# Attention with its query blocks staggered by four steps, and the negated maxima turned into a row through DRAM

## The diff under test

Chunk c of the queries now runs four steps behind chunk c - 1, so one step holds up to four chunks at different keys, and the attention has 12 more steps, of which the first and last 12 are only partly filled. The maxima run 8 steps ahead. Every four maxima steps complete a unit (a chunk of 512 queries): it is negated, split on GpSimd, stored transposed to DRAM in single elements, and loaded from there as a row. Each chunk of `ps_o` is evicted by itself. The operands of head h + 1 are loaded in three parts, one behind each of the first three units of head h: k for the scores, k for the maxima, and the four q transfers.

```diff
-AHEAD = NT + 4
+CHUNK = L // BANK
+UQ = NT // CHUNK
+STAGGER = NT // CHUNK
+AHEAD = 8
 LEAD = 2
+N_UNIT = NH * CHUNK
+FULL = STAGGER * (CHUNK - 1)
+N_STEP = NH * NT + FULL
...
+    begin = FULL + LEAD
+    end = begin + loops * body
+
+    def active(n):
+        return [c for c in range(CHUNK) if 0 <= n - STAGGER * c < NH * NT]
+
+    def scores_before(n):
+        return sum(len(active(m)) for m in range(n))
...
+            def load(h, b, part):
+
+                at = slice(0, ROWS) if part == 0 else slice(MAX_AT, MAX_AT + ROWS)
+                if part < 2:
+                    k = scr["k"][bass.ds(h, 1)].rearrange("o e c t -> (o e c) t")
+                    sp.dma_start(k_op[b][at, :].bitcast(F32),
                                  k.rearrange("(o r) t -> o r t", o=1).to_broadcast([PARTS, PARTS * HD, L]))\
                       .then_inc(op_loaded[b], 16)
+                else:
+                    for base in (0, MAX_AT):
+                        for a in range(PARTS):
+                            q = scr["q"][bass.ds(h, 1), :, a:a + 1].rearrange("o e a t -> (o e) a t")
+                            to = base + PARTS * HD * a
+                            sp.dma_start(q_op[b][to:to + PARTS * HD, :].bitcast(F32), q.to_broadcast([HD, PARTS, L]))\
+                              .then_inc(op_loaded[b], 16)
+
+            def neg_rows(it, v, b, c):
+
+                u = it * units + v
+                sp.wait_ge(neg_ready, u + 1)
+                sp.dma_start(scr["neg"][v % 2].rearrange("a i q -> q a i"), neg_parts[:, :, :].bitcast(F32),
+                             allow_slow_non_contiguous=True)\
+                  .then_inc(neg_stored, 16)
+                sp.wait_ge(neg_stored, it * (16 * units) + 16 * (v + 1))
+                sp.dma_start(q_op[b][ROWS:ROWS + PARTS, BANK * c:BANK * (c + 1)].bitcast(F32),
+                             scr["neg"][v % 2].rearrange("a i q -> a (i q)")).then_inc(row_loaded[v % 2], 16)
+
+            def store(h, b, c):
+                sp.wait_ge(o_taken, h * CHUNK + (CHUNK + c + 1))
+                sp.dma_start(scr["o"][bass.ds(h, 1), :, BANK * c:BANK * c + BANK].rearrange("o e q -> (o e) q"),
+                             o_out[b][32 * c:32 * c + HD + 1, :]).then_inc(o_stored[b], 16)
+
+            def unit(it, v):
+
+                h, c = v // CHUNK, v % CHUNK
+                neg_rows(it, v, h % G, c)
+                if (w := v - STORE_LAG) >= 0:
+                    store(it * G + w // CHUNK, w // CHUNK % G, w % CHUNK)
+                if h >= 2 and c < 3:
+                    if c == 0:
+                        sp.wait_ge(score_ready, it * (units * NT) + (scores_before((h - 1) * NT + FULL)))
+                    if isinstance(it, int) and h + 1 >= NH:
+                        if h + 1 == NH and c == 0:
+                            sp.nop().then_inc(op_loaded[NH % G], 16 * N_LOAD)
+                    else:
+                        load(it * G + (h + 1), (h + 1) % G, c)
...
+            def split_neg(it, v):
+
+                u = it * units + v
+                pool.wait_ge(neg_max, u + 1)
+                if not (isinstance(it, int) and it == 0 and v == 0):
+                    pool.wait_ge(neg_stored, it * (16 * units) + 16 * v)
+                if not (isinstance(it, int) and it == 0 and v < 2):
+                    pool.wait_ge(row_loaded[v % 2], it * (8 * units) + 16 * (v // 2))
+                part = [neg_parts[:, i, :] for i in range(PARTS)]
+                pool.tensor_tensor(part[0], neg[:, :], zeros[:, :], ALU.add).then_inc(neg_chain, 1)
+                pool.wait_ge(neg_chain, u + 1)
+                pool.tensor_tensor(part[1], neg[:, :], part[0].bitcast(F32), ALU.subtract).then_inc(neg_ready, 1)
...
+            def exps(it, n, some=range(CHUNK)):
+
+                for i, c in enumerate(active(n)):
+                    if c in some:
+                        act.wait_ge(score_ready, it * (body * CHUNK) + (scores_before(n) + i + 1))
+                        if i == 0:
+                            act.wait_ge(pv_done, it * body + (n + 1))
+                        act.activation(prob[n % 3][:, BANK * c:BANK * (c + 1)], score_bank(scores_before(n) + i), ACT.Exp)\
+                           .then_inc(exp_done, 1)
+
+            def take_out(it, n):
+                for h, c in ended_group(n):
+                    at = slice(32 * c, 32 * c + 32)
+                    act.wait_ge(pv_done, it * body + (FREE_PROB + n + 1))
+                    act.wait_ge(o_stored[h % G], it * (16 * CHUNK) + (h // G + 1) * (16 * CHUNK))
+                    act.activation(o_out[h % G][at, :], ps_o[at, :], ACT.Copy).then_inc(o_taken, 1)
...
+            def negate(it, u):
+
+                first = isinstance(it, int) and u == 0
+                dve.wait_ge(max_done, it * (body * 2) + (FREE_MAX + (u + 1) * UQ * 2))
                 if not first:
+                    dve.wait_ge(neg_max, it * units + u)
+                    dve.wait_ge(neg_ready, it * units + u)
+                at = UQ * (u % CHUNK)
+                dve.tensor_reduce(neg[:, :], maxes[:, at:at + UQ, :], AX.X, ALU.max, negate=True).then_inc(neg_max, 1)
...
+            def score(it, n, i, c):
+
+                m = n - STAGGER * c
+                b, k = m // NT % G, m % NT
+                if k == 0:
+                    u = n // UQ
+                    pe.wait_ge(row_loaded[u % 2], it * (8 * units) + 16 * (u // 2 + 1))
+                at = scores_before(n) + i
+                pe.wait_ge(exp_done, it * (body * CHUNK) + (at + 1))
+                pe.matmul(score_bank(at), k_op[b][0:TILE_ROWS, P * k:P * (k + 1)],
                           q_op[b][0:TILE_ROWS, BANK * c:BANK * (c + 1)], start=True, stop=True)\
                   .then_inc(score_ready, 1)
...
+            def outputs(it, n):
+
+                pe.wait_ge(exp_done, it * (body * CHUNK) + (scores_before(n + 1) + FREE_SCORE))
+                for c in active(n):
+                    m = n - STAGGER * c
+                    h, k = m // NT, m % NT
+                    if k == 0:
+                        pe.wait_ge(v_ready, it * G + (h + 1))
+                        pe.wait_ge(o_taken, it * units + (h * CHUNK + c + 1))
+                    ins = pe.matmul(ps_o[32 * c:32 * c + 32, :], v_op[h % G][:, k, :],
+                                    prob[n % 3][:, BANK * c:BANK * (c + 1)], start=(k == 0), stop=(k == NT - 1),
+                                    skip_group_check=True)
                 ins.then_inc(pv_done, 1)
...
+            for n in range(FULL):
                 for c in range(CHUNK):
+                    if c in active(n):
+                        score(0, n, active(n).index(c), c)
+                    maxima(0, n + AHEAD, [c])
+                    if n >= LEAD and c == BEFORE_OUT - 1:
+                        outputs(0, n - LEAD)
+
+            def full_step(it, n):
+                for c in range(BEFORE_OUT):
+                    score(it, n, c, c)
+                    maxima(it, n + AHEAD, [c])
+                outputs(it, n - LEAD)
+                for c in range(BEFORE_OUT, CHUNK):
+                    score(it, n, c, c)
+                    maxima(it, n + AHEAD, [c])
+
+            for n in range(FULL, begin):
...
+                    full_step(it, begin + q)
+            for n in range(end, N_STEP):
+                for i, c in enumerate(active(n)):
+                    if i == BEFORE_OUT:
+                        outputs(0, n - LEAD)
+                    score(0, n, i, c)
+                if len(active(n)) <= BEFORE_OUT:
+                    outputs(0, n - LEAD)
+            for n in range(N_STEP - LEAD, N_STEP):
...
+        scr["neg"] = nc.dram_tensor("scr_neg", (2, PARTS, UQ, P), F32).ap()
```

More of the change, by code:

```diff
@@ L732, in __init__ @@
         self.v = [sb(f"v{b}", [P, NT, 32], F32) for b in range(G)]
-        self.neg_parts = sb("neg_parts", [P, P], F32R)
-        self.ident_r = sb("ident_r", [P, P], F32R)
+        self.neg_parts = sb("neg_parts", [P, PARTS, UQ], F32R)
     def fill(self, pool, link, ident):
@@ L745, in fill @@
             link(pool.memset(self.v[b][:, :, HD:2 * HD], 1.0))
-        link(pool.memset(self.neg_parts[:, :].bitcast(F32), 0.0))
-        link(pool.tensor_copy(self.ident_r[:, :], ident[:, :]))
 class Norm2:
@@ L938 @@
 G = 3
-AHEAD = NT + 4
+CHUNK = L // BANK
+UQ = NT // CHUNK
+STAGGER = NT // CHUNK
+AHEAD = 8
 LEAD = 2
-CHUNK = L // BANK
-N_STEP = NH * NT
+N_UNIT = NH * CHUNK
+FULL = STAGGER * (CHUNK - 1)
+N_STEP = NH * NT + FULL
 class HeadOutputs:
@@ L971, in attention, with ended_group @@
     body = G * NT
+    units = G * CHUNK
+    begin = FULL + LEAD
[4 more added lines that the diff above has]
+        return sum(len(active(m)) for m in range(n))
+    def ended_group(n):
+        return [(m // NT, c) for c in range(CHUNK) for m in [n - STAGGER * c] if m % NT == NT - 1 and m >= 0]
     with ExitStack() as ctx:
@@ L981, in attention @@
         ps_o = ctx.enter_context(nc.psum_tensor("ps_o", [P, BANK], F32))
```

(164 more changed lines are left out.)

## The computation

```python
q = ((x @ wq + bq) * HEAD_DIM ** (-0.5)).reshape(b, s, N_HEADS, HEAD_DIM)
k = (x @ wk + bk).reshape(b, s, N_HEADS, HEAD_DIM)
v = (x @ wv + bv).reshape(b, s, N_HEADS, HEAD_DIM)
scores = jnp.einsum('bqhd,bkhd->bhqk', q, k)
p = jax.nn.softmax(scores, axis=-1)
o = jnp.einsum('bhqk,bkhd->bqhd', p, v).reshape(b, s, d)
```

## The kernel as it stood

| | before |
|---|---|
| time, median of 3 (range) | 1261.72 us (1261.55 to 1262.57) |
| profiled execution: time, span | 1263.06 us, 1261.2 us |
| busy share PE, DVE, ACT, POOL | 88%, 78%, 65%, 10% |
| L1180 DVE reduction of maxima | x524, 617.6 us, mean 1220 ns |
| L1135 ACT exponential | x1024, 529.7 us, mean 602 ns |
| L1230 PE maxima matmul | x1048, 433.1 us |
| L1217 PE score matmul | x1024, 381.9 us |
| L1250 PE output matmul | x2048, 283.7 us |

### One profiled run, no edit

One profiled execution on the slowest core, in us unless ns is written; L12 is line 12 of the kernel. 1 busy time (PEld: TensorE's weight loads), 2 busy tenths in 40 slices (PEclk: granted clock), 3 DMA queues, 4 the chain that ended last, 5 costly groups with the idle time before them and its releaser, 6 DMA issues. The chain is left out here.

```text
span 1261.2 us, 20304 instructions
## 1 busy us (share of the span) xinstructions
PE 1105.5 (88%) x6198; PEld 595.1 (47%) x6198; DVE 980.9 (78%) x1194; ACT 814.6 (65%) x1506; POOL 127.5 (10%) x178
## 2 busy tenths in 40 slices
PE   5799992379999989998999899989999968999994
PEld 2588882234333333333333333333333346777773
DVE  5866669278888878887889788878898557677677
ACT  4652521102788768876878678867888746788874
POOL 1400006611000000000000000000000007121110
PEclk9989995755999999998999899999999978999998
DMA  6140300530011011001001101110100201321001
GB/s 140 69 121 19 69 2 9 177 90 7 1 38 32 8 38 36 17 23 39 25 15 37 39 2 36 37 30 10 37 4 2 65 8 34 120 89 61 33 34 34
DMA packets 23922, 53.14 MB, mean 42 GB/s; under 512 B 5268, under 2 KB 16212, under 8 KB 19824
## 3 DMA queue, kind: packets, MB, share of 16 engines
q1 hardware_dynamic: 20557, 50.57, 13.1%
q10 hardware_dynamic: 3228, 1.18, 0.6%
q0 software_dynamic: 32, 0.00, 0.0%
HBM read 40.74 MB, written 6.41 MB: 37 GB/s over the span
## 5 line engine op out<-in xcount | busy, mean ns | idle before, releaser
L1180 DVE TENSOR_REDUCE at_maxes<-ps_m 128x1 f32<-128x1024 f32 x524 | 617.6, 1220 | 125.7 <-PE ps_m L1230 122.4
L1135 ACT ACTIVATE at_prob<-ps_s 128x512 f32<-128x512 f32 x1024 | 529.7, 602 | 158.1 <-PE ps_s L1217 135.1
L1230 PE MATMUL ps_m<-so_k,so_q 64*128 64x512 f32 x1048 | 433.1, 491 | 31.8 <-DMA so_q<-scr_q 25.1
L1217 PE MATMUL ps_s<-so_q,so_k 64*128 64x512 f32 x1024 | 381.9, 452 | 36.1 <-issue 12.4
L1217 PEld LDWEIGHTS ps_s<-so_q,so_k 64*128 64x128 f32 x1024 | 172.6, 187 | 333.0 <-ACT at_prob L1135 297.4
L1250 PE MATMUL ps_o<-at_prob,so_v 128*32 128x512 f32 x2048 | 283.7, 612 | 0.2
L1230 PEld LDWEIGHTS ps_m<-so_k,so_q 64*128 64x128 f32 x1048 | 182.9, 197 | 84.2 <-DVE at_maxes L1180 45.2
L1622 ACT ACTIVATE ex_hid<-ps_h,ex_b_e 128x512 f32<-128x512 f32 x128 | 90.6, 708 | 32.3 <-PE ps_h L1800 29.8
L1623 ACT ACTIVATE ex_hid_hi<-ps_h,ex_b_e 128x512 fp32r<-128x512 f32 x128 | 91.3, 713 | 0.0
L1584 DVE TENSOR_TENSOR ex_hid_lo<-ex_hid,ex_hid_hi 128x512 fp32r<-128x512 f32 x112 | 84.3, 793 | 0.0
L1250 PEld LDWEIGHTS ps_o<-at_prob,so_v 128*32 128x32 f32 x2048 | 41.2, 108 | 74.1 <-ACT at_prob L1135 50.7
(11 more groups left out here) (265 smaller groups left out, 1065.3 us busy)
## 6 DMA issues: line engine op xcount, KB each, us to landing
so_k<-scr_k SPq DMA_DIRECT2D x32, 256.0 KB
so_q<-scr_q SPq DMA_DIRECT2D x64, 128.0 KB
ex_gate_b<-scr_gate SPq DMA_DIRECT2D x8, 1024.0 KB, 4.8
ew_w<-in_L_ffn_w_dram SPq DMA_DIRECT2D x16, 256.0 KB, 3.5
hy_m_fwd<-in_c_fwd_dram SPq DMA_DIRECT2D x1, 2112.0 KB, 7.8
hy_m_inv_i<-in_c_inv_dram SPq DMA_DIRECT2D x1, 2112.0 KB, 8.5
hy_spec_re<-hy_spec_re SPq DMA_DIRECT2D x2, 1056.0 KB, 7.1
hy_spec_im<-hy_spec_im SPq DMA_DIRECT2D x2, 1056.0 KB, 11.8
```

The source lines that it names most:

```text
L1135: act.activation(prob[n % 3][:, BANK * c:BANK * (c + 1)], score_bank(n, c), ACT.Exp)\
L1180: dve.tensor_reduce(maxes[:, n % NT, half:half + 1], ps_m[:, half, :], AX.X, ALU.max)\
L1217: pe.matmul(score_bank(n, c), k_op[b][0:TILE_ROWS, P * k:P * (k + 1)], q_op[b][0:TILE_ROWS, BANK * c:BANK * (c + 1)], start=True, stop=True)\
L1230: ins = pe.matmul(ps_m[:, c // 2, BANK * (c % 2):BANK * (c % 2 + 1)], q_op[b][rows, P * i:P * (i + 1)], k_op[b][rows, BANK * c:BANK * (c + ...
```

## Timing with the edit

The kernel now needs 23.7% more time.

The kernel went from 1261.63 us to 1560.21 us (1552.02 to 1570.21, 4 runs), a ratio of 1.237 with a 95% interval of 1.229 to 1.245. The profiled execution took 1552.02 us, its span 1549.2 us.

A forecast was written before the change was run, and what follows sets the result against it. Full steps of 2.62 us were bound by ScalarE's exponentials (2.07 us) and a nearly full TensorE. 1261.7 - 15 + 4 + 5 gave about 1256 us; +36 us of q-load stops led to 1293 us, range 1252 to 1345.

The forecast's parts named there:

- the price of the store: Store of negated maxima, 1024 pieces of 4 bytes: 2.0 us to land plus 2.4 us for 64 packets per engine.
- just fit: Row of negated maxima: issued at 6.6 us, landing near 9.5 us, within the 10.5 us before a block's first score.
- The stop for the q loads, once a head: Next head's q loads land near 13 us, wanted at 10.5 us: TensorE stops about 2.8 us in 13 heads, +36 us.
- The sum without stops: Whole kernel without new waits: 1261.7 - 15 + 4 + 5, about 1256 us.
- -15 for the tail: After the loop, 14 score-only steps become twelve holding 8 full steps' worth, saving 6 x 2.5 = 15 us.
- +4 at the start: Before the first scores, TensorE stops some 4 us because ScalarE converts weights until near 289 us.
- +5 for evictions and negations: Per head, three more evictions and negations, less a TensorE turn of about 0.25 us: counted 0 to +8 us.
- the 289 us forecast: At the start, ScalarE, converting weights from 285.5 us, has its hands free for scores only near 289 us.

## Afterwards

### Why the prediction was right in its direction and wrong in its size

- **The main cause.** The negated maxima of a block are stored to DRAM transposed, as 1024 pieces of 4 bytes that lie side by side. From the issue of that store to the issue of the row load behind it pass 9.8 us. With the store written in 128 pieces of 32 bytes this is 1.4 us and the kernel takes 1283.7 us instead of 1560.2 us, so 276.5 of the 298.6 us lost hang on the form of this one store. With the 4-byte pieces placed 64 bytes apart it is 2.6 us and the kernel takes 1291.2 us, so the cost is in neighbouring words, not in the count. Both kernels only price the store: their row does not hold the maxima of its own queries, so they do not compute the attention.
- **The step that failed: the price of the store.** The prediction took 2.0 us for a small transfer and 2.4 us for 64 packets on each engine, 4.4 us in all. The first number came from a load of 128 words into SBUF and the second from a queue of loads; neither row was a write of single words to DRAM. The store took 9.8 us. Its packets kept the transfer engines busy for less than half a microsecond of that (share 0.47 in one window of 1 us); nearly all the rest is the wait for the report that it has landed, for which the sum had only the 2.0 us. With the 4-byte pieces spread out it took 2.6 us, so the sum by packets was even too high where words do not touch.
- **The rows "just fit".** That followed from the wrong price. A row issued 9.8 us after its store lands too late for the step that wants it, and TensorE waited 91.7 us for rows, 21 us of it at the start. The prediction had only said that some blocks may miss by a little.
- **The stop for the q loads, once a head.** Its place and its order were right: the loads are issued behind the third unit's row, and the maxima of the next head want them four steps later. The size was 2.8 us a head; it was 10.6 to 16.1 us in ten heads and 1.4 to 3.5 us in three, 152 us in all beside the first load of the kernel. Two things were missed. The loads are issued 5 us later than thought, because the store ahead of them is slow. And they are late themselves where a slow store follows at once: where that store was issued within 0.3 us behind them, TensorE got them 9.2 to 10.9 us after the last issue in nine stops of ten (5.3 us in the other), mostly at the moment when the store had landed; in the three where the store came 1.5 us or less before TensorE went on, or after it, they took 3.2 to 3.7 us. With the 32-byte store, which came only about 4 us behind them, when TensorE had already gone on, it was 3.2 to 3.9 us in every head.
- **Slow stores add up.** With a lead of 12 steps, and the q loads behind the first unit, the kernel took 1460.6 us. SP waits out four stores one after another, 47.7 us of a 57.9 us head, and is idle for only 1.6 us of it, while the work of a head is 42 us. TensorE meets this as stops for the k loads, 158.6 us in 13 heads. The prediction weighed whether each transfer comes in time and had no term for this pace.
- **The clock.** Behind each of the ten long stops for the q loads TensorE's granted clock stays at 0.50 (1.2 GHz) for 3.5 to 6.7 us, and the first step of scores and maxima takes 3.8 to 4.0 us instead of 2.6. The prediction had no term for this.
- **The sum without stops.** It was 1256 us, made of -15 for the tail, +4 at the start and +5 for evictions and negations. The kernel with the 32-byte store and the q loads first, which has no stops for operands past the start, took 1265.4 us (in the profiled execution 1260.8 us, the kernel before 1263.1 us in its own). That the sum came this near was in part luck, as its terms were off on both sides. *Start:* the scores begin at 290.0 us, near the 289 us forecast, but TensorE stood still for 13.7 us before them, not for some 4, and the 25th maxima step starts 11.5 us later than before (334.1 against 322.6 us). What ended the stop was the first row and not ScalarE: the row's store stood in SP's queue behind loads of weights until 284.10 us, though GpSimd had its data ready at 268.3 us. These rows of that kernel, of GpSimd, SP and TensorE, show it (start us, duration):

```profile
268.09 0.20 POOL L1133 TENSOR_TENSOR so_neg_parts<-at_neg,so_neg_parts 128x4 fp32r<-128x4 f32 x1
...
273.17 8.59 SPq L1098 DMA_DIRECT2D ho_wo<-in_L_ffn_wo_dram  x1
...
284.10 0.35 SPq L1064 DMA_DIRECT2D scr_neg<-so_neg_parts  x1
288.52 0.23 SPq L1068 DMA_DIRECT2D so_q<-scr_neg  x1
...
290.00 0.79 PE L1260 MATMUL ps_s<-so_q,so_k 64*128 64x512 f32 x1 [13.67 <-DMA so_q<-scr_neg]
```

*Loop:* an ordinary head takes 42.8 us, where it took 42.3, some 7 us over 15 heads, which bears out the term for evictions and negations; but every third head, where the program's loop over three heads starts again, takes 45.3 to 46.5 us instead of 48.5 to 49.3. From the 25th step to the last maxima matmul this is 648.2 instead of 654.8 us; why the turn of the loop got cheaper stays open. *Tail:* from the last maxima matmul to the last score matmul it fell from 36.5 to 24.3 us, 12 of the 15 us. The last maxima matmul itself came 4.9 us later, by the start and the loop. And `ho_sums` and `ho_o_T` are loaded and inverted on VectorE during the tail, and that chain became the later one: it ends at 1012.5 us, 2 us behind ScalarE's last eviction at 1010.5 us, while before it ended 8.7 us ahead of it. These are rows of VectorE's and ScalarE's timelines (start us, duration; of the kernel before first, then of the one with the 32-byte store and the q loads first).

```profile
1006.00 2.29 DVE L1209 TENSOR_TENSOR ho_o_T<-ho_o_T,ho_sums 120x2048 f32<-120x2048 f32 x1
1016.41 0.60 ACT L1172 ACTIVATE ho_last_o<-ps_o 128x512 f32<-128x512 f32 x1 [1.19 <-PE ps_o L1250]
1018.44 3.36 DVE L1377 RECIPROCAL ho_last_scale<-ao_ps 128x512 f32<-128x512 f32 x1 [10.14 <-PE ao_ps L1406]
```

```profile
1009.87 0.60 ACT L1208 ACTIVATE ho_last_o<-ps_o 128x512 f32<-128x512 f32 x1 [2.10 <-PE ps_o L1287]
1010.24 2.29 DVE L1247 TENSOR_TENSOR ho_o_T<-ho_o_T,ho_sums 120x2048 f32<-120x2048 f32 x1
1013.97 3.36 DVE L1413 RECIPROCAL ho_last_scale<-ao_ps 128x512 f32<-128x512 f32 x1 [1.44 <-PE ao_ps L1442]
```

Before, VectorE waited 10.14 us here for the attention's last step; now it waits 1.44 us. The next stage starts 4.5 us earlier (1013.97 against 1018.44 us), not 12 or 15: 11.5 us lost at the start, 6.6 us won in the loop and 9.4 us won behind the last maxima matmul.

What stays open: why neighbouring words are slow, and why loads issued just before such a store come as late as it does; both are seen, not explained. The 4 us by which the fastest of the changed kernels is still behind the kernel before are less than the spread of its six runs (1257.6 to 1267.2 us), and one cause for them was not found.

### What to carry to other kernels

- Before a transposition is sent through DRAM in single words, price that very form: a store whose neighbouring 4-byte words come from different partitions took 9.8 us for 4 KB, words 64 bytes apart 2.6 us, pieces of 32 bytes 1.4 us. Take the price from no load and from no mean over a queue.
- A slow store costs more than its own wait: loads issued just ahead of it came as late as it did, and where each store is waited for in turn, their sum sets the pace of the loop. So a lead of 12 steps instead of 8 alone gave nothing (1554.2 us).
- When a tail is shortened, follow the gain to the next stage; of 12 us here 4.5 arrived. A chain on VectorE that had run under the tail took back some 2 us, and a first row that stood in a queue behind loads of weights cost more at the start than the loop won.

### What the runs showed of the hardware that was not expected

- 1024 words of 4 bytes side by side in DRAM, written from 128 partitions, kept the transfer engines busy within about 1 us and were reported as landed after 9.8 us; 64 bytes apart, after 2.6 us. The Trainium skill, page "DMA: Bandwidth & Descriptors", section "Anatomy of one DMA — SWDGE (gpsimd) path", says of transfers issued by GpSimd that the update of the semaphore waits for the data write before it, and that this "can cause a surprisingly long delay especially when the write target is HBM". This store was issued by SP. The window of 720 to 721 us, with a share of 0.00 while the store was still waited for until 728.00 us, agrees that the time lies in the completion; that the same bytes in 32-byte pieces landed in the same DRAM after 1.4 us shows that the target alone does not decide. The section "Specifications" of the same page says that below 512 B the engine does read-modify-write. Pieces of 32 bytes (1.4 us) and of 4 bytes spread out (2.6 us) are below that as well and were fast, so the size alone does not decide here.
- Loads with a slow store issued within 0.3 us behind them reached TensorE 9.2 to 10.9 us after the last issue in nine cases of ten, against 3.2 to 3.7 us in the three where the store came later.
- ScalarE's eviction of 32 partitions by 512 took 590 ns, that of 128 by 512 in the kernel before 598 ns. Splitting an eviction into four by partitions costs four times as much.
